# A kernel of four layers on eight cores: B and C copied earlier, softplus reordered, fillers moved and added up to the scan

## The chip, the cores and the metric

The kernel runs on one Trainium2 chip, on all 8 of its cores. No core talks to another; each computes 128 of the 1024 output rows. The metric is the device time in microseconds of the slowest core.

## The reference, cut to what matters

```python
x = x + tanh(g_xattn[0]) * L0_xattn(ctx, layernorm(x))     # a selective scan (SSM)
x = x + tanh(g_ffn[0])   * L0_ffn(layernorm(x))            # 8 experts, top 2, and a shared one
x = x + tanh(g_xattn[1]) * L1_xattn(layernorm(x), ctx)     # 32 heads of 8, rotary positions
x = x + tanh(g_ffn[1])   * L1_ffn(layernorm(x))            # 8 experts, top 2
# L0_xattn, the part that the change touches; e = 256 channels, l = 256 steps, n = 16 states
u     = silu(causal_conv(in_proj_w @ ctx) + conv_b)
dt, B, C = split(x_proj_w @ u)
delta = softplus(dt_proj_w @ dt + dt_proj_b)
state = state * exp(delta * A) + (delta * u) * B           # step by step along l
y     = (sum_n state * C + D * u) * silu(z)
```

## The kernel before

Each core has 128 steps (rows) of one batch element. The state at the first of them comes in closed form from the 128 steps before it: with sums of delta from the end (`sums`), TensorE multiplies these by a diagonal of A (`exponents`, L1118), ScalarE takes the exponential (`factors`, L588), VectorE multiplies by the turned `du_pre` (`step_products`, L806), and TensorE sums over the steps (`state_rows`, L1133). After that come eight groups of two states: ScalarE writes the decays (`decays`, L599), VectorE scans (L828), GpSimd multiplies by C (L478), TensorE sums over n (L1196). The expert layers and the attention follow, with the same program on all cores.

The program is written by hand for each engine: five instruction streams, whose order is the order of the lines, tied by semaphores. Nothing plans or reorders them.

Fillers: `keep_warm(n, bank)` (L1049 to L1052) issues n products of 512 columns of a zeroed bf16 tile `warm`, whose result nobody reads. They stand where TensorE would else wait. `warm` is zeroed by VectorE as its first instruction (L753), and TensorE waits for that.

TensorE's order up to the scan: 6 fillers; the input projection (L1079, after the first load); 2 fillers; the product of delta's two weights (L1084, after a small load); the bias of delta (L1088); 2 fillers; delta before softplus (L1095, needs u and ScalarE's copy of the weight product); B and C (L1100, L1103); 6, 3 and 3 fillers, the threes behind the two logarithms; exponents of the first half of the channels, four blocks (L1118); `spread` of four rows of B over the partitions (L1123, needs GpSimd's bf16 parts); two transposes of `du_pre` (L1147); exponents of the second half, blocks 0 and 1 (into the banks that ScalarE's first two factors have read); spread; blocks 2 and 3; spread; 2 fillers; `state_rows(0)` (L1133).

ScalarE's order there: exponential (L560) and logarithm (L564) for the steps before, exponential for the own steps, the copy of B and C (L570, `bc_own`), logarithm for the own steps, the copy of B's turned rows (L574), the gate of z, then `factors`. GpSimd waits for L570, splits B and C into three bf16 parts (L449 to L455), and then makes `du_pre` (L457) and, when delta is there, `du` (L460).

VectorE's `softplus` (L784) is, for each of the two halves of the steps: L786 (1 + exp), L787 (max(dt, 0) + exp, reads PSUM), L789 (the difference), and behind the logarithm L792. For the steps before, the sums (L799) follow.

Of the kernel before, what the change touches and what calls it, by code (L numbers as in the profile page):

```python
# [18 lines left out]
BF16 = mybir.dt.bfloat16  # L19
U32 = mybir.dt.uint32  # L20
ACT = mybir.ActivationFunctionType
ALU = mybir.AluOpType
# [3 lines left out]
P = 128  # L26
L = 256
T = P
# [27 lines left out]
FILL = 512  # L56
# [39 lines left out]
def program(nc, first, dt_w, x_batch, mixer_w, x_own, consts, consts_bf, kv, wq, wout, bout, gu0, down0, gu1, down1,  # L96
            out):
    ctx = ExitStack()
    with ctx:
        def sb(name, shape, dt=F32):  # L100
            return ctx.enter_context(nc.sbuf_tensor(name, shape, dt))
# [4 lines left out]
        bank = [ctx.enter_context(nc.psum_tensor(f"bank{i}", [P, 512], F32)) for i in range(8)]  # L106
# [38 lines left out]
        bc_own, bc_rest = sb("bc_own", [96, T]), sb("bc_rest", [64, T])  # L145
# [66 lines left out]
        turns, ang_part, ang_abs = sin_t, cos_t, ang_room[:, 0:L + FREQS]  # L212
        k_parts = sb("k_parts", [P, PARTS, 2, L], BF16)
        k_stack = sb("k_stack", [P, NH, L], BF16)
        warm = sb("warm", [P, 512], BF16)
        mean_of = sb("mean_of", [P, 1])
        scratch = nc.dram_tensor("scratch", (PARTS, D, L), BF16, kind="Internal").ap()
        v_ones = sb("v_ones", [P, 2, SETS * 4, BLOCK])
# [67 lines left out]
        DTX_BANK, DT_BANK, BC_BANK, BT_BANK, DU_T, Y_SSM, Y_T = bank[5], bank[7], bank[2], bank[3], bank[4], bank[4], bank[3]  # L286
# [231 lines left out]
        def _(act):  # L518
            ch = Chain(act, act_step)
# [38 lines left out]
            def softplus_exp(own):  # L558
                act.wait_ge(abs_ready, own + 1)
                ch.then(act.activation(soft_exp[own], soft_abs[own], ACT.Exp), exp_ready)  # L560

            def softplus_ln(own):
                act.wait_ge(exp_ready, own + 1)
                ch.then(act.activation(soft_ln[own], soft_exp[own], ACT.Ln, bias=1.0), ln_ready)  # L564

            softplus_exp(0)
            softplus_ln(0)
            softplus_exp(1)
            act.wait_ge(bc_proj, 1)
            ch.then(act.activation(bc_own[:, :], BC_BANK[0:96, 0:T], ACT.Copy), bc_copied)  # L570
            softplus_ln(1)
            act.wait_ge(bc_proj, 2)
            act.wait_ge(row_ones, 2)
# [170 lines left out]
        def _(dve):  # L744
            ch = Chain(dve, dve_step)
# [32 lines left out]
            dt = dt_all[:, :, 0:T + 1], dt_all[:, :, T:L]  # L778
# [4 lines left out]

            def softplus(own, to, done):  # L784
                dve.wait_ge(exp_ready, own + 1)
                ch.then(dve.tensor_scalar(soft_sum[own], soft_exp[own], 1.0, None, ALU.add))  # L786
                ch.then(dve.scalar_tensor_tensor(soft_both[own], dt[own], 0.0, soft_exp[own], ALU.max, ALU.add))  # L787
                ch.behind()
                ch.then(dve.scalar_tensor_tensor(soft_abs[own], soft_sum[own], 1.0, soft_both[own], ALU.subtract, ALU.subtract))  # L789
                dve.wait_ge(ln_ready, own + 1)  # L790
                ch.behind()
                ch.then(dve.tensor_tensor(to[:, :, :], soft_ln[own], soft_abs[own], ALU.subtract), done)  # L792

            softplus_abs(0)
            softplus_abs(1)
            softplus(0, delta_pre, None)
            ch.behind()
            for e in range(HALVES):
                ch.then(dve.tensor_tensor_scan(sums[:, e, ::-1], one[:, :].broadcast_to([P, T]), delta_pre[:, e, T:0:-1], 0.0,  # L799
                                               ALU.mult, ALU.add), sums_ready)  # L800
            softplus(1, delta, delta_ready)

            def step_products(i):
# [244 lines left out]
        def _(pe):  # L1048
            def keep_warm(n, spare):  # L1049

                for _ in range(n):
                    pe.matmul(spare[:, 0:FILL], warm[:, 0:P], warm[:, 0:FILL], start=True, stop=True)  # L1052

            def turn_m0():

# [10 lines left out]
            def turn_at():  # L1066

                for e in range(HALVES):
                    pe.wait_ge(x_at_ready, e + 1)
                    pe.transpose(XNT_BANKS[e][:, 0:T], xs["at"][:, e * P:(e + 1) * P], ident_f[:, :]).then_inc(  # L1070
                        norm["at"]["xnt_ready"], 1)
                keep_warm(2, bank[3])


            pe.wait_ge(warm_zero, 1)
            keep_warm(6, bank[4])
            pe.wait_ge(ld_first, 16)
            for e in range(HALVES):
                pe.matmul(bank[e][:, 0:L + TAPS - 1], w_in[:, e * P:(e + 1) * P], ctx_s[:, :],  # L1079
                          start=True, stop=True).then_inc(xin_ready, 1)  # L1080
            keep_warm(2, bank[4])
            pe.wait_ge(ld_dt, 16)
            for k in range(HALVES):
                last = pe.matmul(DTX_BANK[:, k * D:(k + 1) * D], w_lo[:, k * P:(k + 1) * P], w_dt, start=True, stop=True)  # L1084
            last.then_inc(dtx_ready, 1)
            pe.wait_ge(row_ones, 1)
            for e in range(HALVES):
                pe.matmul(DT_BANK[:, e * L:(e + 1) * L], b_dt[:, e * P:(e + 1) * P], ones_row[:, :], start=(e == 0),  # L1088
                          stop=False, skip_group_check=True)
            keep_warm(2, bank[4])  # L1090
            pe.wait_ge(dtx_copied, 1)
            for k in range(HALVES):
                pe.wait_ge(u_ready, k + 1)
                for e in range(HALVES):
                    last = pe.matmul(DT_BANK[:, e * L:(e + 1) * L], w_dtx[:, k, e * P:(e + 1) * P], u[:, k, :],  # L1095
                                     start=False, stop=(k == 1), skip_group_check=True)
# [16 lines left out]
            def exponents(e, blocks):  # L1113
                pe.wait_ge(diag_a_ready, e + 1)
                pe.wait_ge(sums_ready, e + 1)
                for k in blocks:
                    rows = slice(k * BLOCK, (k + 1) * BLOCK)
                    pe.matmul(ARG_BANKS[4 * e + k][:, :], sums[rows, e, :], diag_a[rows, e, :, :].rearrange("p n j -> p (n j)"),  # L1118
                              start=True, stop=True).then_inc(arg_ready, 1)

            def spread(to, row, n, done):
                for j in range(4):
                    last = pe.matmul(to[:, j * T:(j + 1) * T], sel_b[:, row + n + j:row + n + j + 1].broadcast_to([96, P]), bc3[:, :],  # L1123
                                     start=True, stop=True)
                last.then_inc(done, 1)
# [16 lines left out]
            pe.wait_ge(bc_copied, 2)  # L1142
            pe.wait_ge(bc_ready, 1)
            spread(WIDE_BANK, 0, 4, b_ready)
            pe.wait_ge(du_pre_ready, 1)
            for e in range(HALVES):
                last = pe.transpose(DU_T[:, e * P:(e + 1) * P], du_pre[:, e, :], ident_f[:, :])  # L1147
            last.then_inc(du_turned, 1)
            pe.wait_ge(factor_ready, 2)
            exponents(1, range(0, 2))  # L1150
            pe.wait_ge(b_copied, 1)
            spread(WIDE_BANK, 0, 8, b_ready)
            pe.wait_ge(factor_ready, 3)
            exponents(1, range(2, 4))
            pe.wait_ge(delta_ready, 1)
# [21 lines left out]
            for g in range(GROUPS):  # L1177
# [12 lines left out]
                for j in range(2 if g < C_BY_POOL else 1):  # L1190
# [4 lines left out]
                    for e in range(HALVES):  # L1195
                        last = pe.matmul(Y_SSM[:, e * P:(e + 1) * P], hc[:, g % 4, j, e, :], ident_f[:, :], start=False,  # L1196
                                         stop=(g == GROUPS - 1), skip_group_check=True)
# [79 lines left out]
            for half, to in enumerate(Q_BANKS):  # L1277
                for e in range(HALVES):
                    pe.wait_ge(norm["at"]["xnt_copied"], e + 1)
                    last = pe.matmul(to[:, 0:D // 2], xnt[:, e, :], w_q[:, e, half * D // 2:(half + 1) * D // 2],  # L1280
                                     start=(e == 0), stop=(e == 1))
# [249 lines left out]
```

## Time and profile before

| | us |
|---|---|
| median of 3 runs (lowest, highest) | 110.26 (110.24, 110.63) |
| the profiled execution | 110.34 |
| its slowest core, first to last instruction (core 1) | 108.5 |
| its other cores | 106.6 to 107.6 |
| busy on core 1: TensorE, ScalarE, VectorE, GpSimd | 101.4, 71.4, 69.6, 46.4 |

The rows come from this one execution. Their first number is the time from the start of the core's span. The busy time of TensorE includes fillers (43 products of `warm`, 12.8 us of it). The granted clock is given as a share of TensorE's full clock of 2.4 GHz; 0.5 is its lower level, 1.2 GHz. Cores are told apart, since the slowest sets the time.

### The profile page before, as it was taken

To read this page: it belongs to the slowest core of one execution; us is meant where nothing else is said; L and a number is where in the kernel's file an instruction comes from. 1 tells how busy PE (TensorE), PEld (TensorE's weight loads), DVE (VectorE), ACT (ScalarE), POOL (GpSimd) and SP (SyncE) were. 2 spreads that over 40 slices of the span, in tenths; PEclk is the share of its full clock that TensorE was granted. 3 is DMA by queue.
4 is the path that set the end of the run, shared out by engine and by line. 5 is a ranking of instruction groups with operands and counts; after the bars stand their busy time and mean duration, and the time that the engine had idled before them with its cause. 6 is when DMAs were issued, how large, how long until landed. Compare 5 with 4: busy or idle time off the path is not lost.

```text
span 108.5 us, 2235 instructions; the slowest of 8 cores (106.6 to 108.5 us)
## 1 busy us (share of the span) xinstructions
PE 101.4 (93%) x797; PEld 68.8 (63%) x797; DVE 69.6 (64%) x174; ACT 71.4 (66%) x156; POOL 46.4 (43%) x87
## 2 busy tenths in 40 slices
PE   5899989999999999999999998898899999999990
PEld 2468433568889765676769853556676675558870
DVE  1099899928999628997651148399889448743201
ACT  4477989399998067797859641789997723533310
POOL 6396569986999960694000005556420000000000
PEclk9999999599999999999999999999999999999999
DMA  2899999999999999811355400000000000000001
GB/s 37 249 138 281 272 299 333 332 305 315 270 345 354 304 322 318 302 44 37 108 139 145 145 12 0 0 6 0 0 6 0 6 0 0 3 0 0 0 3 48
DMA packets 5691, 14.86 MB, mean 137 GB/s; under 512 B 736, under 2 KB 2528, under 8 KB 5608
## 3 DMA queue, kind: packets, MB, share of 16 engines
q1 hardware_dynamic: 5680, 14.72, 44.7%
q8 instruction: 6, 0.10, 0.4%
q14 instruction: 5, 0.04, 0.1%
HBM read 14.20 MB, written 0.52 MB: 136 GB/s over the span
## 4 chain that ended last, share of the span: by engine, by line
PE 68%; ACT 13%; DVE 10%; DMA 3%; issue 2%; POOL 0%; DVEq 0%; POOLq 0%
PE bank L1235 17%; PE bank L1257 11%; ACT bank L599 5%; PE bank L1052 5%; PE bank L1196 4%; PE bank L1341 3%; DMA firsts<-in_first 3%; PE bank L1118 3%; PE bank L1246 3%; PE bank L1302 3%; PE bank L1095 2%; PE bank L1331 2%; PE bank L1133 2%; ACT room L701 2%; PE bank L1292 2%
## 5 line engine op out<-in xcount | busy, mean ns | idle before, releaser
L1235 PE MATMUL bank<-w_gu,xnt 128*128 128x384 f32 (+4 forms) x80 | 25.2, 461 | 0.1
L1235 PEld LDWEIGHTS bank<-w_gu,xnt 128*128 128x128 f32 x80 | 14.7, 189 | 8.1 <-issue 0.8
L960 DVE SCALAR_TENSOR_TENSOR experts_room<-experts_room,weight,bank 128x176 f32<-128x176 f32 (+9 forms) x25 | 7.7, 355 | 10.4 <-ACT experts_room L658 10.3
L1052 PE MATMUL bank<-warm 128*128 128x512 bf16 x43 | 12.8, 426 | 1.2 <-DVE mean_of L754 1.2
L1257 PE MATMUL bank<-w_down,experts_room 128*128 128x256 f32 (+1 forms) x56 | 13.6, 381 | 0.0
L989 DVE TENSOR_REDUCE mx<-bank 128x2 f32<-128x512 f32 x16 | 9.9, 682 | 2.6 <-PE bank L1302 2.6
L658 ACT ACTIVATE experts_room<-bank,rstd_m 128x384 f32<-128x384 f32 (+2 forms) x10 | 5.5, 553 | 9.2 <-PE bank L1235 9.2
L1257 PEld LDWEIGHTS bank<-w_down,experts_room 128*128 128x128 f32 (+1 forms) x56 | 9.9, 190 | 1.3 <-issue 0.3
L828 DVE TENSOR_TENSOR_SCAN room<-bank,room 128x512 f32<-128x512 f32 x8 | 9.4, 1214 | 0.4 <-ACT bank L599 0.4
L599 ACT ACTIVATE bank<-delta,a_neg 128x127 f32<-128x127 f32 x32 | 9.7, 364 | 0.0
L478 POOL TENSOR_TENSOR room<-room,experts_room 128x512 f32<-128x512 f32 x7 | 8.7, 1274 | 1.2 <-DVE room L828 1.0
L731 ACT ACTIVATE room<-bank 128x512 f32<-128x512 f32 x16 | 8.8, 598 | 0.6 <-PE bank L1331 0.5
L1196 PE MATMUL bank<-ident_f,room 128*128 128x128 f32 x60 | 8.4, 285 | 0.4 <-POOL room L478 0.2
L1196 PEld LDWEIGHTS bank<-ident_f,room 128*128 128x128 f32 x60 | 7.5, 191 | 1.3 <-POOL room L478 1.0
L683 ACT ACTIVATE k_stack<-consts_b 32x1024 bf16<-32x1024 bf16 x8 | 8.0, 1043 | 0.1
L468 POOL TENSOR_TENSOR room<-du,experts_room 128x512 f32<-128x512 f32 x6 | 7.5, 1273 | 0.5 <-ACT experts_room L604 0.4
L1052 PEld LDWEIGHTS bank<-warm 128*128 128x128 bf16 x43 | 4.3, 109 | 5.1 <-issue 1.4
L345 POOL TENSOR_TENSOR room<-room,cos_t 128x128 f32<-128x128 f32 x1 | 0.4, 399 | 16.0 <-ACT room L696 16.0
L701 ACT ACTIVATE room<-bank 96x512 bf16<-96x512 f32 x8 | 4.5, 592 | 2.8 <-PE bank L1292 2.6
L1331 PE MATMUL bank<-room,k_stack 128*128 128x128 bf16 x64 | 6.1, 220 | 0.2 <-DVE room L994 0.2
L1302 PE MATMUL bank<-k_stack,room 96*128 96x256 bf16 x32 | 5.9, 274 | 0.3 <-ACT room L701 0.3
L673 ACT ACTIVATE experts_room<-bank 128x384 f32<-128x384 f32 (+2 forms) x10 | 4.5, 453 | 2.0 <-PE bank L1246 1.9
(227 smaller groups left out, 188.8 us busy)
## 6 DMA issues: line engine op xcount, KB each, us to landing
w_gu<-in_gu SPq DMA_DIRECT2D x6, 768.0 KB, 14.5
w_down<-in_down SPq DMA_DIRECT2D x8, 384.0 KB, 14.7
k_stack<-scratch SPq DMA_DIRECT2D x9, 128.0 KB
w_gu<-in_gu SPq DMA_DIRECT2D x1, 777.0 KB, 9.9
w_gu<-in_gu SPq DMA_DIRECT2D x1, 776.0 KB, 15.9
w_down<-in_down SPq DMA_DIRECT2D x2, 256.0 KB, 18.8
w_gu<-in_gu SPq DMA_DIRECT2D x1, 512.0 KB, 15.2
kvs<-in_kv SPq DMA_DIRECT2D x1, 384.0 KB, 5.9
```

The source lines that it names most:

```text
L478: ch.then(pool.tensor_tensor(hc[:, g % 4, :, :, :], states[:, g % 4, :, :, :], of.unsqueeze(2).broadcast_to([P, 2, HALVES, T]), ALU.mult), ...
L599: ins = act.activation(to[:, j, e, 1:T], delta[:, e, 1:T], ACT.Exp, scale=a_neg[:, e, n:n + 1])
L683: ch.then(act.activation(k_stack[STACK:, heads, :], sel_head[:, heads].unsqueeze(2).broadcast_to([BLOCK, 4, L]), ACT.Copy), k_sel)
L731: ch.then(act.activation(p_exp[:, m % EXP_RING, :, :, :], S2_BANKS[m % 3][:, :].rearrange("p (h k l) -> p h k l", h=2, k=2), ACT.Exp, scal ...
L828: ch.then(dve.tensor_tensor_scan(states[:, g % 4, :, :, :].rearrange("p j e l -> p (j e l)"), DA_BANKS[g % RING][:, :], dbu[:, 2 * g:2 * g ...
L989: ch.then(dve.tensor_reduce(mx[:, 2 * m:2 * m + 2], S1_BANKS[m % 3][:, :].rearrange("p (h k) -> p h k", h=2), AX.X, ALU.max), max_done)
L1052: pe.matmul(spare[:, 0:FILL], warm[:, 0:P], warm[:, 0:FILL], start=True, stop=True)
L1196: last = pe.matmul(Y_SSM[:, e * P:(e + 1) * P], hc[:, g % 4, j, e, :], ident_f[:, :], start=False, stop=(g == GROUPS - 1), skip_group_chec ...
L1235: last = pe.matmul(banks[c % 2][:, 0:cols.stop - cols.start], xnt[:, e, :], w[:, e, cols], start=(e == 0), stop=(e == 1))
L1257: last = pe.matmul(Y_MOE[:, 0:D], ht[0:rows, c % 2, i, :], w_down[k][0:rows, c * KT + i, :], start=(c == 0 and i == 0), stop=(c == n - 1 a ...
L1302: last = pe.matmul(S1_BANKS[m % 3][:, s * L:(s + 1) * L], q_stack[0:STACK, h, :], k_stack[0:STACK, h, :], start=True, stop=True)
L1331: last = pe.matmul(S2_BANKS[m % 3][:, (2 * s + kt) * T:(2 * s + kt + 1) * T], k_stack[:, h, kt * P:(kt + 1) * P], q_stack[:, h, :], start= ...
```

## The change

The diff has five parts. The tile `warm` has one column instead of 512, and the fillers read it through a broadcast. One filler is added ahead of the first load (7 for 6), and the two fillers behind the input projection move behind the product of delta's weights. ScalarE copies B and C behind the first exponential instead of behind the second. VectorE's L787 goes ahead of L786. Four fillers are added between the exponents: one behind the first spread, two behind the transposes, one behind the second spread.

```diff
--- before.py
+++ after.py
@@ -212,7 +212,7 @@
         turns, ang_part, ang_abs = sin_t, cos_t, ang_room[:, 0:L + FREQS]
         k_parts = sb("k_parts", [P, PARTS, 2, L], BF16)
         k_stack = sb("k_stack", [P, NH, L], BF16)
-        warm = sb("warm", [P, 512], BF16)
+        warm = sb("warm", [P, 1], BF16)
         mean_of = sb("mean_of", [P, 1])
         scratch = nc.dram_tensor("scratch", (PARTS, D, L), BF16, kind="Internal").ap()
         v_ones = sb("v_ones", [P, 2, SETS * 4, BLOCK])
@@ -564,10 +564,10 @@
                 ch.then(act.activation(soft_ln[own], soft_exp[own], ACT.Ln, bias=1.0), ln_ready)
 
             softplus_exp(0)
+            act.wait_ge(bc_proj, 1)
+            ch.then(act.activation(bc_own[:, :], BC_BANK[0:96, 0:T], ACT.Copy), bc_copied)
             softplus_ln(0)
             softplus_exp(1)
-            act.wait_ge(bc_proj, 1)
-            ch.then(act.activation(bc_own[:, :], BC_BANK[0:96, 0:T], ACT.Copy), bc_copied)
             softplus_ln(1)
             act.wait_ge(bc_proj, 2)
             act.wait_ge(row_ones, 2)
@@ -783,8 +783,8 @@
 
             def softplus(own, to, done):
                 dve.wait_ge(exp_ready, own + 1)
+                ch.then(dve.scalar_tensor_tensor(soft_both[own], dt[own], 0.0, soft_exp[own], ALU.max, ALU.add))
                 ch.then(dve.tensor_scalar(soft_sum[own], soft_exp[own], 1.0, None, ALU.add))
-                ch.then(dve.scalar_tensor_tensor(soft_both[own], dt[own], 0.0, soft_exp[own], ALU.max, ALU.add))
                 ch.behind()
                 ch.then(dve.scalar_tensor_tensor(soft_abs[own], soft_sum[own], 1.0, soft_both[own], ALU.subtract, ALU.subtract))
                 dve.wait_ge(ln_ready, own + 1)
@@ -1049,7 +1049,7 @@
             def keep_warm(n, spare):
 
                 for _ in range(n):
-                    pe.matmul(spare[:, 0:FILL], warm[:, 0:P], warm[:, 0:FILL], start=True, stop=True)
+                    pe.matmul(spare[:, 0:FILL], warm.broadcast_to([P, P]), warm.broadcast_to([P, FILL]), start=True, stop=True)
 
             def turn_m0():
 
@@ -1073,16 +1073,16 @@
 
 
             pe.wait_ge(warm_zero, 1)
-            keep_warm(6, bank[4])
+            keep_warm(7, bank[4])
             pe.wait_ge(ld_first, 16)
             for e in range(HALVES):
                 pe.matmul(bank[e][:, 0:L + TAPS - 1], w_in[:, e * P:(e + 1) * P], ctx_s[:, :],
                           start=True, stop=True).then_inc(xin_ready, 1)
-            keep_warm(2, bank[4])
             pe.wait_ge(ld_dt, 16)
             for k in range(HALVES):
                 last = pe.matmul(DTX_BANK[:, k * D:(k + 1) * D], w_lo[:, k * P:(k + 1) * P], w_dt, start=True, stop=True)
             last.then_inc(dtx_ready, 1)
+            keep_warm(2, bank[4])
             pe.wait_ge(row_ones, 1)
             for e in range(HALVES):
                 pe.matmul(DT_BANK[:, e * L:(e + 1) * L], b_dt[:, e * P:(e + 1) * P], ones_row[:, :], start=(e == 0),
@@ -1142,14 +1142,17 @@
             pe.wait_ge(bc_copied, 2)
             pe.wait_ge(bc_ready, 1)
             spread(WIDE_BANK, 0, 4, b_ready)
+            keep_warm(1, bank[2])
             pe.wait_ge(du_pre_ready, 1)
             for e in range(HALVES):
                 last = pe.transpose(DU_T[:, e * P:(e + 1) * P], du_pre[:, e, :], ident_f[:, :])
             last.then_inc(du_turned, 1)
+            keep_warm(2, bank[2])
             pe.wait_ge(factor_ready, 2)
             exponents(1, range(0, 2))
             pe.wait_ge(b_copied, 1)
             spread(WIDE_BANK, 0, 8, b_ready)
+            keep_warm(1, bank[2])
             pe.wait_ge(factor_ready, 3)
             exponents(1, range(2, 4))
             pe.wait_ge(delta_ready, 1)
```

## Rows read from the trace of the kernel before

**Rows 1.** Spans and mean granted clock of the cores.

```profile
core 0: 107.5 us, clock 1.000
core 1: 108.5 us, clock 0.984
...
core 3: 106.6 us, clock 1.000
...
core 6: 107.6 us, clock 1.000
```

**Rows 2.** Core 1, two stretches: length, busy PE, PEld, DVE, ACT, POOL, then granted clock, DMA.

```profile
15.00:18.50 3.50, 3.08 (x19) 1.05 (x16) 3.40 (x7) 3.50 (x8) 2.53 (x4) 1.00 0.97 324
18.50:22.00 3.50, 3.50 (x44) 2.18 (x43) 3.47 (x8) 1.57 (x4) 3.50 (x4) 0.51 0.99 338
```

**Rows 3.** The chain on core 1: start, us, what.

```profile
19.04 0.85 PE bank L1052 x2
19.89 1.87 PE bank L1133 x32
...
22.74 2.39 ACT bank L599 x8
```

**Rows 4.** The chain on core 6.

```profile
14.39 1.15 PE bank L1118 x8
...
19.52 0.43 PE bank L1052 x2
19.95 1.01 PE bank L1133 x32
...
21.82 2.39 ACT bank L599 x8
```

**Rows 5.** Timeline of TensorE on core 6: start, us, instructions, idle before them.

```profile
15.39 0.40 PE L1123 MATMUL bank<-bc,consts_b 96*128 96x128 bf16 x4
15.80 0.44 PE L1147 MATMUL bank<-ident_f,du_pre 128*128 128x128 f32 x2
16.68 1.13 PE L1118 MATMUL bank<-late,sums 32*128 32x512 f32 x4 [0.44 <-ACT room L588]
17.73 0.40 PE L1123 MATMUL bank<-bc,consts_b 96*128 96x128 bf16 x4
18.06 1.13 PE L1118 MATMUL bank<-late,sums 32*128 32x512 f32 x4
```

**Rows 6.** Timeline of TensorE on core 0.

```profile
1.18 2.74 PE L1052 MATMUL bank<-warm 128*128 128x512 bf16 x6 [1.18 <-DVE mean_of L754]
3.75 2.10 PE L1079 MATMUL bank<-firsts 128*128 128x259 f32 x4
5.63 1.06 PE L1052 MATMUL bank<-warm 128*128 128x512 bf16 x2
```

**Rows 7.** Timeline of TensorE on core 3.

```profile
5.24 0.59 PE L1052 MATMUL bank<-warm 128*128 128x512 bf16 x2
```

**Rows 8.** Timeline of VectorE on core 1.

```profile
0.85 0.27 DVE L753 MEMSET warm<- 128x256 uint32 x1 [0.85 <-PEq L1524]
```

**Rows 9.** Timeline of ScalarE on core 6.

```profile
11.50 0.42 ACT L560 ACTIVATE room<-room 128x258 f32<-128x258 f32 x1 [0.46 <-DVE room L782]
...
12.58 0.25 ACT L570 ACTIVATE bc_own<-bank 96x128 f32<-96x128 f32 x1
```

**Rows 10.** Timeline of VectorE on core 6.

```profile
12.61 0.43 DVE L789 SCALAR_TENSOR_TENSOR room<-room 128x258 f32<-128x258 f32 x1
...
13.61 0.89 DVE L799 TENSOR_TENSOR_SCAN sums<-one,delta_pre 128x128 f32<-128x128 f32 x2
...
15.24 0.79 DVE L789 SCALAR_TENSOR_TENSOR room<-room 128x256 f32<-128x256 f32 x1
```

**Rows 11.** Timeline of GpSimd on core 6.

```profile
15.03 0.71 POOL L457 TENSOR_TENSOR du_pre<-delta_pre,u 128x256 f32<-128x256 f32 x1
```

**Rows 12.** Line L1123 on core 1: ns shortest/median/longest.

```profile
L1123 PEld LDWEIGHTS bank<-bc,consts_b x32: 95/98/153, 14.8 to 28.8; 96*128 96x128 bf16 x32
```

## The prediction, as it stands on record

> **What bounds the kernel now.** I began with the spans and clocks of the cores, since the time is that of the slowest one. Seven cores end between 106.6 and 107.6 us at a granted TensorE clock of 1.000. Core 1 ends at 108.5 us with a mean clock of 0.984 [rows 1]. So the first thing to see is that the slowest core is slowest where its clock fell. The view of busy time in stretches puts the fall on core 1 between 18.5 and 22.0 us: the clock there is 0.51, that is the lower of the two levels, 1.2 GHz instead of 2.4 [rows 2]. Before it fell, TensorE was busy 3.08 us of 3.50.
>
> What the fall costs is read from the chains of core 1 and of core 6, an undisturbed core. From the two fillers ahead of the state products (L1133) to the first decay (L599) core 1 takes 22.74 - 19.04 = 3.70 us [rows 3] and core 6 takes 21.82 - 19.52 = 2.30 us [rows 4]: the fillers 0.85 against 0.43, the state products with the turn behind them the rest. That is 1.40 us. From the first decay on the cores take the same time (core 1: 108.5 - 22.74 = 85.8; core 6: 107.6 - 21.82 = 85.8). Without the fall core 1 would end at 107.1, and core 6 would set the time, at 107.6.
>
> On every core the chain up to the scan runs through TensorE, with ScalarE's first two factors in it. The only idle of TensorE in it is 0.44 us on core 6 ahead of the second half of the exponents, which waits until ScalarE has read the first two banks [rows 5]. Behind the spread that follows, the next exponents start without idle (17.73 + 0.33, at 18.06).
>
> The cores also differ at the start. On core 0 the two fillers at 5.63 still take 1.06 us in all; on core 3 the two at 5.24 take 0.59 [rows 6, 7]. The array still ran at 1.2 GHz on the one and at 2.4 on the other, although both show 1.000 as granted. Core 3 ends at 106.6, core 0 at 107.5.
>
> **Part 1: four fillers between the exponents.** A filler at full clock takes 0.43/2 = 0.215 us [rows 4]. On core 6 the spread starts at 15.39 and holds TensorE until about 15.39 + 0.33 = 15.72; the two transposes start at 15.80, when du_pre is there, at 15.03 + 0.71 = 15.74 [rows 5, 11]. Two transposes of 128 columns hold TensorE 0.22. With du_pre early (part 2) the line is: 15.72 + 0.215 (filler) + 0.22 (transposes) + 0.43 (two fillers) = 16.59, against 16.68, when the second exponents start today. The first three fillers cost nothing, with 0.09 us to spare; what hides them is ScalarE's reading of the first two banks, and without that cover they would cost 0.65. The fourth stands behind the spread of group 8, where nothing is waited for: +0.22 on every core. It moves the state products, the copy and the first decay by as much, for ScalarE waits for these.
>
> What the fillers take away is the fall on core 1: -1.40. Core 1 then ends near 108.5 - 1.40 + 0.22 = 107.3 and is out of the race. The trace of before can't show whether the fall goes. What stands for it: the stretch before the fall is the one in which TensorE has its 0.38 to 0.44 us of idle and its 32-row products, and just there 0.65 us of idle or late work become full-width work. The bounds are the whole 1.40 and nothing; I take the whole, since seven cores with nearly the same work didn't fall, so that core 1 fell by little.
>
> The Trainium skill speaks against this part. "TensorE: Matmul & The Clock Gate", section "HAM oscillation — how this bites in real kernels", ties such a fall to waits between bursts of matmuls, each several times as long as the idle here. By that page no fall would have been due, and fillers in so short an idle would have nothing to mend; the trace disagrees in so far as the clock did fall, with 0.38 us as the longest idle ahead of it. If the page is right about the cause, the time is that of the first rival.
>
> **Part 2: copy of B and C behind the first exponential.** On core 6 the first exponential starts at 11.50 and ends at 11.92, and the copy starts at 12.58 [rows 9]; the product it reads was issued long before on TensorE. It can start at about 11.95, 0.63 us earlier. GpSimd's five steps on B and C and du_pre behind them (15.03 today [rows 11]) are then ready at about 14.4, once delta_pre is there (before the sums, which start at 13.61 [rows 10]). This feeds the cover of part 1 and is worth nothing by itself. What is queued behind the copy on ScalarE is the first logarithm, 0.25 us later; VectorE needs it after its two sums, 0.4 us behind. Cost 0. The unknown is a neighbour: GpSimd's steps move by 0.63 us onto VectorE's last softplus steps and sums. The nearest row is the second half's L789, 0.79 us against 0.43 of the first half's, and it ran while GpSimd made du_pre [rows 10, 11]. So a meeting can cost 0.36. The sums of the first half end near 13.61 + 0.45 = 14.06, and TensorE with its fillers comes at 14.32 to 14.39 [rows 4, 10]: about 0.25 are covered. The start of the exponents moves by 0 to +0.1 (0.36 - 0.25); it gains nothing, as the fillers hold TensorE until then. I take 0.
>
> The Trainium skill, "SBUF — State Buffer", section "Who interferes with whom", says that a VectorE instruction with two SBUF inputs and a GpSimd instruction that reads SBUF block each other. The 0.79 agrees with it.
>
> **Part 3: softplus reordered.** Two VectorE instructions change places, the same work. The one that reads PSUM now goes first, so that its longer tail may lie beside the other: 0 to -0.1 for sums and delta. TensorE's 12 fillers cover it: 0.
>
> **Part 4: delta's weight product ahead of two fillers.** The same TensorE work in another order; ScalarE gets the product 0.43 to 0.86 us earlier. Behind it u is what the next product waits for on early cores and TensorE itself on late ones: 0. The wait for the small DMA comes earlier too; its landing is not in the rows. If it made TensorE wait, it would be by a few tenths, at most the 0.6 to 1.06 of the two fillers.
>
> **Part 5: the start.** The zeroed tile shrinks from 512 columns to one, so its memset falls from 0.27 to some 0.06 us [rows 8], and fillers start at 0.97 instead of 1.18. There are seven instead of six: each 0.427 at the low clock (1.18 to 3.75 for six [rows 6]), so they end at 0.97 + 2.99 = 3.96. On core 0, where the first load was there at 3.75, that is +0.21; on core 6 the load came at 3.96: 0. In return the array works 0.21 earlier, and I take its rise to come about 0.2 earlier, worth half of that: -0.1. Its bounds: 0, and core 3's start, -0.9 (107.5 - 106.6 [rows 1]).
>
> **Sum.** Core 0: 107.5 + 0.22 + 0.21 - 0.1 = 107.8. Core 6: 107.6 + 0.22 - 0.1 = 107.7. The slowest core is at 107.8. Around the span lie 110.34 - 108.5 = 1.84 us: 109.65. The profiled run stands 0.08 over the median of 110.26. Who is slowest changes from run to run by some 0.1; I say **109.7**, 0.5% less. The fall is worth 1.40 to one core, and only 0.9 of it can reach the chip's time, since core 6 stands behind it.
>
> **Rivals.** (a) The fall isn't tied to how full TensorE is, or only moves to other cores: then the slowest core is core 1 as before with the fourth filler, 110.34 + 0.22, about 110.5. For it: core 3 had nearly the same schedule and clock start without falling. Against it: the fall's place. (b) The start helps more: late cores rise as early as core 3, and all end near 107.1: 109.0. For it: cores differ by 0.9 for the clock alone. Against it: only 0.21 us of work is new. (c) The meeting of VectorE and GpSimd is dearer, or the three fillers aren't covered: 109.9 to 110.2. (d) On the other side: a filler whose weights and columns are all one column, read again and again, streams slower. The only such rows are weights (L1123: 0.098 us a load, no slower [rows 12]); no row has such columns. It decides from 0.06 us more for a filler: some 18 lie on the path. At twice the 0.215 us, 16 at the full clock give +3.4: 113.
>
> **How the numbers follow.** Forecast 0.62 (109.4 to 110.0), (a) 0.14, (b) 0.09, (c) 0.08, (d) 0.07. About 0.5% is what a measurement of this kernel can tell from no change, that is 109.71; the forecast's own cases lie on both sides of it, 0.36 under and 0.26 over. Faster 0.36 + 0.09 = 0.45; same 0.26 + 0.14 + 0.08 = 0.48; slower 0.07. The range leaves out (d) and half of (b): 109.2 to 110.6.
>
> **What would show it.** Right: all cores at a clock of 1.000; from the fillers ahead of L1133 to the first decay 2.3 us on all; no idle, or under 0.1, ahead of the second exponents; du_pre some 0.6 earlier; spans at most 107.9. Wrong: a core with 0.5 between 15 and 25 us; a filler over 0.22 us at full clock; second exponents later than 2.3 us behind the first; idle behind the first product for the small DMA.

## The result, and the profile after

The changed kernel takes 109.48 us (median of 22 runs, 109.17 to 110.9), the kernel before on the same chips 110.16 (22 runs, 109.46 to 110.63). The ratio is 0.9951 with a 95% interval of 0.9934 to 0.9968: 0.5% less, the size forecast (109.7 against 110.26 is 0.9949). Ratios, and the counts of cores further on, leave out the few runs that lie over 1.5% above the fastest of their kernel or in which one half of the chip ran at a lower clock; medians are over all runs.

The profiled execution of after took 109.23 us. Spans and clocks of its cores, as [rows 1]:

```profile
core 0: 106.7 us, clock 1.000
core 1: 107.4 us, clock 1.000
core 2: 107.3 us, clock 0.999
core 3: 107.1 us, clock 0.998
core 4: 107.5 us, clock 1.000
core 5: 106.6 us, clock 0.999
core 6: 106.6 us, clock 0.998
core 7: 107.4 us, clock 1.000
```

No core is at 0.984. Of what is missing to 1.000 on core 3, all lies behind TensorE's last product: the clock is 1.00 up to 106 us and 0.84 from there to the end. The two stretches of [rows 2], on core 1 of after:

```profile
15.00:18.50 3.50, 3.50 (x25) 1.54 (x22) 3.27 (x7) 3.41 (x8) 2.41 (x3) 1.00 0.99 310
18.50:22.00 3.50, 3.50 (x58) 1.97 (x58) 3.50 (x8) 2.77 (x8) 3.50 (x4) 1.00 0.96 319
```

TensorE is busy 3.50 of 3.50 us where it was 3.08, and the clock stays. The chain of core 1 of after, as [rows 3, 4]:

```profile
13.90 1.14 PE bank L1118 x8
15.04 0.33 PE bank L1123 x4
15.37 0.22 PE bank L1052
15.59 0.22 PE bank L1148 x2
15.81 0.43 PE bank L1052 x2
16.24 1.11 PE bank L1118 x4
17.36 0.33 PE bank L1123 x4
17.69 0.22 PE bank L1052
17.91 1.06 PE bank L1118 x4
...
19.73 1.05 PE bank L1133 x32
...
21.60 2.40 ACT bank L599 x8
```

On core 6 of before the first exponents start at 14.32, as TensorE's timeline shows; the chain of [rows 4] counts them only from 14.39, where the fillers ahead of them end.

```profile
14.32 1.14 PE L1118 MATMUL bank<-late,sums 32*128 32x512 f32 x8
```

The three fillers now fill the line between the two halves of the exponents: 16.24 - 13.90 = 2.34 us from one to the other, against 16.68 - 14.32 = 2.36 before [rows 5]. The fourth stands at 17.69 with nothing beside it. From the first exponents to the first decay it is 21.60 - 13.90 = 7.70 us, against 21.82 - 14.32 = 7.50 [rows 4]. The same stretch takes 7.49 to 7.51 us on the seven cores of before without a fall, and 7.69 to 7.79 on the eight of after.

One thing is new. On cores 2, 3 and 4 TensorE waits for the sums ahead of the first exponents; this is TensorE's timeline of core 4:

```profile
11.00 2.78 PE L1052 MATMUL bank<-warm 128*128 128x512 bf16 x12
13.98 1.14 PE L1118 MATMUL bank<-late,sums 32*128 32x512 f32 x8 [0.20 <-DVE sums L799]
```

VectorE's timeline on that core shows why, beside GpSimd's:

```profile
12.14 0.60 DVE L789 SCALAR_TENSOR_TENSOR room<-room 128x258 f32<-128x258 f32 x1
...
13.31 0.89 DVE L799 TENSOR_TENSOR_SCAN sums<-one,delta_pre 128x128 f32<-128x128 f32 x2
```

```profile
12.03 0.42 POOL L453 TENSOR_TENSOR bc_rest<-bc_own,bc 64x128 f32<-64x128 f32 x1
```

L789 of the first half takes 0.60 us where it took 0.43 [rows 10]: GpSimd's first subtraction now began just ahead of it. It is so on six cores (all but 0 and 6).

### The profile page after: what moved, and what is told of

The parts are those of the page before. It is cut to its first block, busy times and chain, and to the rows that moved or that the text cites. A ratio compares the mean times of both kernels' runs of the same rounds, so it can differ in the third digit from the quotient of the medians.

```text
span 107.5 us, 2245 instructions; the slowest of 8 cores (106.6 to 107.5 us)
## 1 busy us (share of the span) xinstructions
PE 101.2 (94%) x802; PEld 68.6 (64%) x802; DVE 69.4 (65%) x174; ACT 71.4 (66%) x156; POOL 46.5 (43%) x87
## 4 chain that ended last, share of the span: by engine, by line
PE 64%; DVE 15%; ACT 15%; issue 3%; POOL 0%; DVEq 0%; POOLq 0%
PE bank L1238 17%; PE bank L1260 11%; ACT bank L599 5%; PE bank L1052 5%; PE bank L1199 4%; PE bank L1344 3%; PE bank L1118 3%; PE bank L1249 3%; PE bank L1305 3%; DVE early L765 2%; PE bank L1334 2%; ACT room L701 2%; PE bank L1295 2%; ACT room L707 2%; DVE room L994 1%
## 5 line engine op out<-in xcount | busy, mean ns | idle before, releaser
L1052 PE MATMUL bank<-warm 128*128 128x512 bf16 x48 | 14.2, 417 | 0.9 <-DVE mean_of L754 0.9
L1052 PEld LDWEIGHTS bank<-warm 128*128 128x128 bf16 x48 | 4.8, 107 | 5.1 <-issue 1.7
```

The source lines that it names most:

```text
L1052: pe.matmul(spare[:, 0:FILL], warm.broadcast_to([P, P]), warm.broadcast_to([P, FILL]), start=True, stop=True)
```

## How often the clock falls

The experiments gave 78 runs of the kernel before, and each run lists the mean clock of every core. A core with a fall shows 0.984. In before this is so for 39 of 240, 35 of 136 and 50 of 248 cores in the three groups of runs, together 124 of 624, one core in five. At least one core fell in 61 of the 78 runs, and in all 61 a fallen core was the slowest. A fallen core takes 108.0 to 108.1 us on average, another 107.0; the runs with a fall have medians of 110.09, 109.98 and 109.95 in the three groups, those without one 109.33, 109.34 and 109.16. In changed kernels the count tells more than the median, so the table gives both. The third column is the ratio to before on the same chip; the last is the mean, over the runs that the ratio counts, of the slowest core that did not fall. Three of e12's twelve runs are not in its ratio; each has a core of 108.8 or 108.9 us at a clock of 1.000.

| kernel | median, us | ratio (95%) | fallen cores | slowest unfallen, us |
|---|---|---|---|---|
| before (three groups) | 109.89, 109.94, 109.87 | 1 | 124 of 624 | 107.5, 107.5, 107.4 |
| after | 109.48 | 0.9951 (0.9934 to 0.9968) | 0 of 160 | 107.7 |
| e1: before + four fillers | 109.48 | 0.9968 (0.9946 to 0.9991) | 0 of 96 | 107.7 |
| e2: after - four fillers | 110.46 | 1.0065 (1.0039 to 1.009) | 37 of 96 | 107.5 |
| e3: after - the fourth | 109.14 | 0.9933 (0.9908 to 0.9958) | 0 of 72 | 107.4 |
| e4: after, copy back | 109.38 | 0.9957 (0.9936 to 0.9979) | 0 of 96 | 107.6 |
| e5: after, start back | 109.48 | 0.9948 (0.993 to 0.9967) | 0 of 56 | 107.7 |
| e6: after, two fillers back | 109.38 | 0.9942 (0.992 to 0.9964) | 0 of 48 | 107.6 |
| e7: before + four elsewhere | 110.7 | 1.0062 (1.004 to 1.0085) | 13 of 48 | 108.0 |
| e8: after, four of 64 columns | 110.2 | 1.0005 (0.997 to 1.004) | 7 of 88 | 107.5 |
| e9: e2, copy back | 109.92 | 1.0022 (0.9987 to 1.0057) | 23 of 88 | 107.3 |
| e10: e2, start back | 110.43 | 1.005 (1.0019 to 1.008) | 31 of 96 | 107.5 |
| e11: e3 - two ahead of L1133 | 108.85 | 0.9914 (0.9884 to 0.9944) | 0 of 80 | 107.0 |
| e12: e11, six at the start | 109.28 | 0.9941 (0.9895 to 0.9987) | 0 of 72 | 107.3 |

## The experiments

**Which part made the gain (e1, e2).** The theory: the four fillers end the fall. The rival: the other parts did it.

e1 puts only the fillers into the kernel before:

```diff
             spread(WIDE_BANK, 0, 4, b_ready)
+            keep_warm(1, bank[2])
...
             last.then_inc(du_turned, 1)
+            keep_warm(2, bank[2])
...
             spread(WIDE_BANK, 0, 8, b_ready)
+            keep_warm(1, bank[2])
```

> The kernel before with the four fillers between the exponents and nothing else of the change. Theory (the fillers end the fall of TensorE's clock): every core shows 0.997 or more as mean clock in every run, where the kernel before has one core at about 0.984; the slowest span is that of an ordinary late core, 107.6 + 0.22, and as du_pre is late here, the three fillers are covered only in part: transposes start at 15.8 as before, two fillers behind them end at 16.45, inside the idle of 0.44, so cost is 0 to 0.1. Time 109.6 to 109.8. Rival (the fall has another cause): a core at 0.98 stays, 110.4 to 110.5. Rival (the gain is the other parts'): 110.2.

Measured 109.48, no fallen core of 96. The four fillers alone give the clock back; the time agrees with that of after within the intervals. The three fillers are covered here too, without the earlier copy: 7.70 to 7.72 us from the first exponents to the first decay on the eight cores, the fourth's 0.22 included.

e2 takes the same four lines out of after.

> The changed kernel without its four fillers between the exponents. Theory: in most runs at least one core falls to 0.98 again, and its span is 1.2 to 1.4 us over its neighbours'; time 109.9 to 110.3, the idle ahead of the second exponents is back at 0.4 to 0.6 us. Rival (the earlier copy, the earlier start or the shorter memset made the gain): clocks stay at 1.000 and the time is 109.3, 0.2 under the changed kernel's, for the fourth filler is gone.

Measured 110.46, with 37 fallen cores of 96. The theory holds, and one thing goes past it: without the fillers the rest of the change is slower than before, by 0.65%. The fall hits twice as many cores as in before.

**The fourth filler (e3).**

```diff
             spread(WIDE_BANK, 0, 8, b_ready)
-            keep_warm(1, bank[2])
```

> The changed kernel without the filler behind the second spread (L1154); the other three stay. Theory: three fillers in the idle are enough, the clock stays, and the uncovered one gives back its 0.22 us on every core: 109.25. Rival: with three the clock falls in some runs, so that one core in some runs shows 0.98 and the median is 109.5 or over.

Measured 109.14 and no fallen core of 72. The chain of its core 2:

```profile
14.00 1.14 PE bank L1118 x8
...
17.46 0.33 PE bank L1123 x4
17.78 1.06 PE bank L1118 x4
...
19.61 1.05 PE bank L1133 x32
...
21.48 2.39 ACT bank L599 x8
```

21.48 - 14.00 = 7.48 us from the first exponents to the first decay, and 7.47 or 7.48 on the other seven cores: 0.22 less than after's 7.70, and no more than before's 7.50. The first three fillers cost nothing, the fourth 0.22. The medians differ by 0.34, the intervals overlap; the chain is the firmer number. Three fillers are enough.

**The copy of B and C (e4).** ScalarE's copy goes back behind the second exponential.

```diff
             softplus_exp(0)
-            act.wait_ge(bc_proj, 1)
-            ch.then(act.activation(bc_own[:, :], BC_BANK[0:96, 0:T], ACT.Copy), bc_copied)
             softplus_ln(0)
             softplus_exp(1)
+            act.wait_ge(bc_proj, 1)
+            ch.then(act.activation(bc_own[:, :], BC_BANK[0:96, 0:T], ACT.Copy), bc_copied)
             softplus_ln(1)
```

> The changed kernel with the copy of B and C behind the second exponential, as before. Theory A (the earlier copy is what gives the three fillers their cover): du_pre is ready 0.6 us later, the transposes wait for it with one filler ahead, and TensorE reaches the second exponents 0.0 to 0.1 later than ScalarE frees the banks: 0 to +0.1. Theory B (the earlier copy puts GpSimd's steps on VectorE's last softplus steps): the 0.2 to 0.28 us of idle ahead of the first exponents, seen on cores 2, 3 and 4 of the changed kernel, goes away, and those cores gain 0.2 us; the time follows only as far as such a core is the slowest: 0 to -0.2. Both together: 109.3 to 109.6.

Measured 109.38. VectorE on its core 0:

```profile
11.97 0.43 DVE L789 SCALAR_TENSOR_TENSOR room<-room 128x258 f32<-128x258 f32 x1
```

TensorE on the same core:

```profile
13.64 1.14 PE L1118 MATMUL bank<-late,sums 32*128 32x512 f32 x8
...
16.05 1.13 PE L1118 MATMUL bank<-late,sums 32*128 32x512 f32 x4
```

L789 is at 0.43 again, and no core waits for the sums. In return the transposes wait for `du_pre`, and the second exponents come 16.05 - 13.64 = 2.41 us behind the first, against 2.34. From the first exponents to the first decay it is 7.72 to 7.79 us on the eight cores, against 7.69 to 7.73 on seven of after (7.79 on core 6). Both theories hold in the trace and partly cancel: up to 0.09 lost, up to 0.2 gained. The copy moves the time by nothing that can be measured while the fillers are there.

**The start (e5) and the order of two fillers (e6).**

```diff
-        warm = sb("warm", [P, 1], BF16)
+        warm = sb("warm", [P, 512], BF16)
...
-                    pe.matmul(spare[:, 0:FILL], warm.broadcast_to([P, P]), warm.broadcast_to([P, FILL]), start=True, stop=True)
+                    pe.matmul(spare[:, 0:FILL], warm[:, 0:P], warm[:, 0:FILL], start=True, stop=True)
...
-            keep_warm(7, bank[4])
+            keep_warm(6, bank[4])
```

> The changed kernel with the start as before: warm has 512 columns and is read plainly, six fillers ahead of the first load. Theory: the shorter memset and the seventh filler nearly cancel. Cores whose load lands early start the input projection 0.2 us earlier, those that rise late to the full clock rise 0.2 us later: 109.4 to 109.6, clocks stay at 0.997 or more on every core. Rival 1: the start was part of the gain, then 109.7 or more. Rival 2: the seventh filler is a pure cost of 0.2 us, then 109.25. A filler at full clock takes the same 0.215 us with the plain operand as with the broadcast one.

```diff
+            keep_warm(2, bank[4])
             pe.wait_ge(ld_dt, 16)
...
             last.then_inc(dtx_ready, 1)
-            keep_warm(2, bank[4])
```

> The changed kernel with the two fillers ahead of the product of delta's weights again. Theory: no difference, 109.3 to 109.6, since the next product waits for u on cores that rise early and for TensorE itself on the others. Rival: ScalarE's copy of the weight product comes 0.43 to 0.86 us later and pushes u on late cores: 109.6 to 109.8.

Measured 109.48 and 109.38. Neither part shows in the time. Two fillers take 0.43 us in the chain of after as in that of before [rows 4]. A filler through the broadcast takes what a plain one takes; the rows of line L1052, core 2 of after and then core 2 of e5 (shortest/median/longest, ns):

```profile
L1052 PE MATMUL bank<-warm x48: 376/381/631, 0.9 to 66.0; 128*128 128x512 bf16 x48
```

```profile
L1052 PE MATMUL bank<-warm x44: 376/379/634, 1.2 to 66.0; 128*128 128x512 bf16 x44
```

**Work elsewhere, and the width of the work (e7, e8).** Is it added work of TensorE that helps, or work in that place?

```diff
-            keep_warm(3, bank[2])
+            keep_warm(7, bank[2])
             state_turn(0)
```

> The kernel before with four more fillers, not between the exponents but behind the first state products (7 where 3 stand). Same added work of TensorE. Theory (what counts is how full TensorE is ahead of the fall): cores at 0.984 stay as frequent as in the kernel before, about one core in six. They cost TensorE some 0.6 us behind the first state products, of which the scan sees what the second products and the turn see; 109.9 to 110.5. Rival (any added TensorE work helps, or the fall is by chance): clocks at 1.000 on all cores.

Measured 110.7, 13 fallen cores of 48: the same four fillers behind the first state products leave the fall as frequent as in before, and all cores pay 0.5 us for them. TensorE on core 0, in stretches (length, busy time, granted clock, DMA):

```profile
17.00:17.50 0.50, 0.50 (x4) 0.98 0.93 277
17.50:18.00 0.50, 0.50 (x2) 0.50 0.76 258
```

Its timeline:

```profile
15.34 1.13 PE L1118 MATMUL bank<-late,sums 32*128 32x512 f32 x4 [0.40 <-ACT room L588]
...
21.36 1.68 PE L1052 MATMUL bank<-warm 128*128 128x512 bf16 x7
```

The fall begins near 17.5, again with the exponents of 32 rows and the idle of 0.40 behind TensorE. The four fillers come 4 us later, when the clock is already down, so e7 shows that they do nothing behind the fall. Whether they would do something ahead of it in another place, outside the idle, was not tried.

e8 keeps the four instructions in their place and cuts them to 64 columns:

```diff
-            keep_warm(1, bank[2])
+            keep_warm(1, bank[2], 64)
...
-            keep_warm(2, bank[2])
+            keep_warm(2, bank[2], 64)
...
-            keep_warm(1, bank[2])
+            keep_warm(1, bank[2], 64)
```

> The changed kernel with its four fillers between the exponents cut from 512 to 64 columns. Theory (full-width columns count, not the instruction): nearly as without them, cores at 0.984 come back in at least one run of two, median 109.8 to 110.4. Rival (any instruction in the idle is enough): no core under 0.997, and the time is 0.2 us under the changed kernel's, 109.25, since the uncovered filler now takes 0.03 us.

Measured 110.2, with 7 fallen cores of 88, in 7 of 11 runs. TensorE on core 5, a fallen one, first its timeline, then the stretch in which the clock fell (columns as above):

```profile
14.96 0.41 PE L1148 MATMUL bank<-ident_f,du_pre 128*128 128x128 f32 x2
15.21 0.22 PE L1052 MATMUL bank<-warm 128*128 128x64 bf16 x2
15.95 1.13 PE L1118 MATMUL bank<-late,sums 32*128 32x512 f32 x4 [0.51 <-ACT room L588]
```

```profile
18.50:19.00 0.50, 0.50 (x6) 0.74 1.01 338
```

With full width 0 of 160 cores fell, with an eighth of it 7 of 88, with none 37 of 96. The columns count; an instruction in the gap isn't enough. The narrow ones aren't nothing either: the idle ahead of the second exponents is 0.51 us with them and 0.63 without, and fewer cores fall.

**Why after without fillers falls more often (e9, e10).** Both are e2 with one more part undone, the copy in e9 and the start in e10.

> The changed kernel without its four fillers and with the copy of B and C at its old place. Question: why the changed kernel without its fillers fell on 37 of 96 cores, more often than the kernel before (74 of 376). Theory A (the earlier copy did it: the transposes move 0.4 us forward and leave one idle of 0.6 us instead of two short ones): low cores back to about one in five, 109.9 to 110.1. Theory B (the start did it): as often as without fillers, two in five, 110.5.

> The changed kernel without its four fillers and with the old start (six fillers, plain tile of 512 columns). Theory A (the earlier copy raised the number of falls): two low cores in five, as without fillers, 110.4 to 110.6. Theory B (the start raised it): one in five, 109.9 to 110.1.

Measured 23 of 88 and 31 of 96 fallen cores. With the copy back the count can't be told from that of before (one in five), with the start back it stays near a third. That points to the earlier copy, but 23 of 88 and 31 of 96 are too close to settle it. The trace shows what the copy does; TensorE on core 3 of e10, which fell:

```profile
15.21 0.39 PE L1147 MATMUL bank<-ident_f,du_pre 128*128 128x128 f32 x2
16.23 1.13 PE L1118 MATMUL bank<-late,sums 32*128 32x512 f32 x4 [0.63 <-ACT room L588]
```

The transposes follow the spread at once, and the idle behind them grows from 0.44 to 0.63 us (0.63 on all eight cores of e2 and e10, 0.28 to 0.38 in e9). That this idle brings the additional falls is not shown; whether the start adds something stays open.

**A better version (e11, e12).** If three fillers hold the clock, the two ahead of the state products may be spare, and these stand on the chain.

```diff
             spread(WIDE_BANK, 0, 8, b_ready)
-            keep_warm(1, bank[2])
...
             pe.wait_ge(factor_ready, 4)
-            keep_warm(2, bank[6])
             state_rows(0)
```

> The changed kernel with the three covered fillers only, and without the two fillers ahead of the first state products, which stand on the chain. If the clock stays, each core's first decay comes 0.43 us earlier than with three fillers (109.14 there): 108.7, if VectorE's fourth product of the factors is ready by then (it is, some 1 us before). Rival: with 0.43 us less of full-width work the clock falls on some cores, and the median is 109.5 or over.

Measured 108.85, ratio 0.9914 (0.9884 to 0.9944), no fallen core of 80: the best kernel of the study. Core 3's chain, then ScalarE's timeline:

```profile
13.94 1.14 PE bank L1118 x8
...
18.78 0.33 PE bank L1123 x4
19.11 1.06 PE bank L1133 x32
...
20.98 2.39 ACT bank L599 x8
```

```profile
18.96 1.18 ACT L588 ACTIVATE room<-bank 128x512 f32<-128x512 f32 x2
20.19 0.28 ACT L620 ACTIVATE s_t<-bank 128x128 f32<-128x128 f32 x1
```

20.98 - 13.94 = 7.04 us from the first exponents to the first decay, 0.44 less than e3. Little more is to be expected there: ScalarE's last factors end at 18.96 + 1.18 = 20.14, and its copy of the products starts at 20.19.

e12 has six instead of seven fillers at the start besides.

> As the kernel with three fillers and without the two ahead of the state products, and with six instead of seven fillers at the start behind the short memset. If the seventh filler only holds up the input projection on cores whose load is early, 0.0 to 0.2 us less than with seven: 108.6. Rival: TensorE idles for the load and the cores rise later to the full clock: 0.1 to 0.3 us more.

Measured 109.28, ratio 0.9941 (0.9895 to 0.9987), no fallen core of 72. The intervals of e11 and e12 overlap. But in 5 of e12's 12 runs the slowest core takes 108.0 to 108.9 us at a clock of 0.997 or more, while in e11's 10 runs no core is over 107.4. The profile of e12 is of one of its ordinary runs; in it TensorE waits 0.19 to 0.48 us for the first load on six of eight cores, where after's cores wait on one (0.21) and e11's on none. Core 1:

```profile
0.92 2.74 PE L1052 MATMUL bank<-warm 128*128 128x512 bf16 x6 [0.92 <-DVE mean_of L754]
4.14 1.71 PE L1079 MATMUL bank<-firsts 128*128 128x259 f32 x4 [0.48 <-DMA firsts<-in_first]
```

That points to the rival, that the seventh filler helps. No profile caught one of the late cores, so what makes them late isn't shown.

## Why the prediction was right, and where it was not

**The fall sets the time: right.** In 61 of 78 runs of before a fallen core was the slowest. The prediction had one execution and couldn't know how often.

**The four fillers end it: right,** by e1 and e2 together with the counts, and by e8 for the width. That the whole fall would go and not a part of it was a bet on one execution, argued from seven cores that didn't fall; that a fifth of the cores fall fits the argument. Rival (a), that the fall has another cause or only moves, is out: 0 of 96 cores fell with the fillers alone, 37 of 96 without them. The prediction drew from the Trainium skill, "TensorE: Matmul & The Clock Gate", section "HAM oscillation — how this bites in real kernels", that no fall was due and that the time would stay at 110.5. The section tells of falls behind waits several times as long, and the conclusion goes further than its words; in this case's traces the clock falls with waits of 0.4 us, and filling them ends it.

**Only part of the 1.40 reaches the chip's time: right in kind, with 0.9 a little high.** Runs of before with a fall take 0.64 to 0.79 us more than those without one. After takes 109.48, 0.15 to 0.3 over the runs of before without a fall, and the slowest unfallen core went from 107.5 to 107.7, where the sum had 107.6 and 107.8.

**The time itself:** the forecast of 109.7 is 0.2 over the 109.48 measured; 0.1 of that is its base, 110.26 where the median of 22 runs is 110.16. The sum had 107.8 for the slowest core, which is 107.7 on average, and 1.84 around the span, which is 1.81. It named the 0.08 by which the profiled run stood over the median and didn't take it off.

**Three fillers covered, the fourth at 0.22: right.** 0 and 0.22 by e3. The earlier copy isn't needed for the cover, as part 2 had it: e1.

**The copy "worth nothing by itself": its term was mis-sized.** The step took 0 with a bound of +0.1 for the meeting of GpSimd's steps with VectorE's. The meeting itself is smaller than the 0.36 it feared, 0.60 - 0.43 = 0.17, but on three of eight cores nothing covers it: TensorE stands idle for 0.20 to 0.28 us there. The bound of 0.1 subtracted a cover of 0.25 read on core 6; on cores 2, 3 and 4 of after the fillers end earlier against the sums (0.47 us behind the start of the sums on core 4, 0.78 on core 6 of before), and the cover is gone. Cores 1, 5 and 7 meet too (0.60 or 0.61), but their fillers end only 0.04 to 0.07 us ahead of the exponents, so little of it shows as idle; on core 6 GpSimd is late itself and doesn't meet (0.45). The Trainium skill's rule, "SBUF — State Buffer", section "Who interferes with whom", agrees with the 0.60 for 0.43. The loss can't be seen in the time of e4, where it is gone: those cores aren't in every run the slowest (in after's profile core 4 was), and the earlier `du_pre` gives up to 0.09 back. Rival (c), with 109.9 to 110.2, had the meeting but priced it too high. The step also had nothing on falls: without the fillers, the kernels with the earlier copy show more of them (e2, e10); that the copy is the cause isn't shown (e9).

**Softplus reordered:** from L786's start to L789's 0.66 us before (11.95 to 12.61 on core 6) and 0.67 after (11.47 to 12.14 on core 4): 0, as taken; it never gives the 0.1 of its bound.

**Product ahead of fillers:** 0, e6. TensorE didn't wait for the small load: on core 6 of after, the earliest, it starts at 4.82, right behind the input projection.

**The start:** fillers run from 0.92 (forecast 0.97), and the input projection starts at 3.87 to 3.90 where the load is early (3.96). The credit of 0.1 for an earlier rise can't be told from nothing (e5). Rival (b) needs all cores to rise early; they still differ by 0.9 us (106.6 to 107.5). Rival (d) is out: 0.381 against 0.379 us for a filler.

## What to carry to other kernels

On several cores the time is the slowest one's, so read each core's mean clock before the chain: a fault that hits one core in five hits four runs in five. Fill short waits with full-width work where they lie, if another engine's work covers it; the same work behind the fall did nothing. Count fallen cores over many runs rather than compare medians alone. When the clock holds, take the fillers away that stand on the chain: of those tried, three covered ones did the work of six.

## What was not expected of the hardware

- The clock fell to half with TensorE busy 3.08 of 3.50 us ahead of it and its longest wait 0.38 us. The same program didn't fall on four cores in five.
- The width of the fillers matters: 512 columns 0 of 160 fallen cores, 64 columns 7 of 88, none 37 of 96.
- Where short waits lie seems to matter too: with two transposes moved, so that 0.44 us of idle became 0.63, 31 and 37 of 96 cores fell (e10, e2), against 124 of 624 before; with the copy back it was 23 of 88 (e9), too close to both to settle it.
